# A count matrix and its transpose kept in DRAM as one byte an element instead of two, in a graph network kernel

**Profiler page.** The page is one execution under the profiler, slowest core; times in us unless marked ns, Lnnn a source line. Parts: engine busy times, 40 slices in busy tenths (PEclk is TensorE's granted clock), DMA queues, the critical chain, the costliest instruction groups (busy, mean ns, idle before and its releaser), DMA issues.

```text
span 5598.5 us, 59001 instructions
## 1 busy us (share of the span) xinstructions
PE 3676.9 (66%) x21633; PEld 3217.7 (57%) x21633; DVE 2308.9 (41%) x6179; ACT 2081.3 (37%) x3413; POOL 1760.2 (31%) x1745
## 2 busy tenths in 40 slices
PE   2655556545535655556767666686676489898998
PEld 1544445545435555556666666676665467777776
DVE  7755455545532222244445211142223344444445
ACT  1544445444433222343335422343234233333331
POOL 2000000000014455445555510000000677777770
PEclk9877778778767788878888888888888689999999
DMA  3656566565544444453333333323332367777775
GB/s 128 188 173 190 159 192 191 174 182 170 180 153 147 162 162 163 188 191 132 131 131 114 137 132 133 132 113 133 133 133 88 118 197 249 242 259 241 248 258 181
DMA packets 318981, 941.72 MB, mean 168 GB/s; under 512 B 97134, under 2 KB 172309, under 8 KB 303460
## 3 DMA queue, kind: packets, MB, share of 16 engines
q1 hardware_dynamic: 196346, 741.64, 36.0%
q0 software_dynamic: 107008, 136.32, 9.3%
q10 hardware_dynamic: 15338, 59.95, 3.3%
HBM read 655.60 MB, written 330.75 MB: 176 GB/s over the span
## 4 chain that ended last, share of the span: by engine, by line
DMA 42%; POOL 15%; SPq 14%; PE 8%; issue 6%; DVE 6%; ACT 6%; another core or an unknown queue 2%; ACTq 1%; DVEq 0%; POOLq 0%
DMA PAN<-counts 26%; POOL PAN L416 14%; SPq L809 12%; DMA PAN<-turned 9%; DMA counts<-BB 7%; PE PS L541 2%; SPq L815 2%; PE PS L1644 1%; ACT CX L469 1%; DVE CX L479 1%; ACT CX L466 1%; DVE CP L479 1%; ACT CP L469 1%; PE PS L524 1%
## 5 line engine op out<-in xcount | busy, mean ns | idle before, releaser
L416 POOL DMA_INDIRECT PAN<-table,src_i x832 | 813.8, 978 | 1388.2 <-DMA table<-DEG 1111.5
L541 PE MATMUL PS<-XR,BB 125*125 125x385 bf16 x2500 | 667.7, 358 | 635.1 <-ACT PAN L761 616.5
L880 POOL DMA_INDIRECT shares<-dst_f,spare x832 | 819.0, 984 | 829.4 <-DMA shares<-dst_f,spare 738.6
L634 PE MATMUL PS<-CX,XH 125*128 125x376 f32 x2000 | 562.5, 369 | 480.4 <-ACT CX L469 239.5
L541 PEld LDWEIGHTS PS<-XR,BB 125*125 125x125 bf16 x2500 | 369.8, 148 | 734.2 <-ACT PAN L761 629.3
L750 ACT ACTIVATE BB<-PS 125x1000 bf16<-125x1000 f32 (+1 forms) x350 | 425.3, 1215 | 730.8 <-DMA counts<-BB 666.5
L634 PEld LDWEIGHTS PS<-CX,XH 125*128 125x128 f32 x2000 | 382.7, 236 | 521.0 <-issue 472.7
L479 DVE CAST CX<-PAN 125x3125 fp32r<-125x3125 bf16 x80 | 230.5, 2882 | 857.9 <-DMA PAN<-counts 514.4
L543 PE MATMUL PS<-ident_h,BB 125*125 125x125 bf16 x2500 | 575.0, 230 | 0.0
L858 POOL DMA_DIRECT2D turned<-PAN x50 | 99.6, 1992 | 1414.1 <-ACT PAN L761 1414.1
L634 PE MATMUL PS<-CX,XL 125*128 125x376 f32 x2000 | 539.9, 357 | 0.0
(11 more groups left out here) (323 smaller groups left out, 6634.8 us busy)
## 6 DMA issues: line engine op xcount, KB each, us to landing
PAN<-counts SPq DMA_DIRECT2D x300, 762.9 KB
shares<-SSB SPq DMA_DIRECT2D x70, 1600.0 KB, 34.6
XP<-shares SPq DMA_DIRECT2D x50, 1600.0 KB
PAN<-shares SPq DMA_DIRECT2D x50, 1600.0 KB
counts<-BB SPq DMA_DIRECT2D x50, 1525.9 KB
turned<-PAN POOLq DMA_DIRECT2D x50, 1525.9 KB, 28.5
PAN<-turned SPq DMA_DIRECT2D x100, 762.9 KB
BB<-start_penalty SPq DMA_DIRECT2D x104, 512.0 KB, 5.0
```

The lines of the kernel that those rows point to most:

```text
L416: nc.gpsimd.indirect_dma_start(out=gbuf[g % 2][:, k, :], out_offset=None, in_=source, in_offset=bass.IndirectOffsetOnAxis(ap=src_i[:, t:t ...
L541: nc.tensor.matmul(agg_wide, count_tile[t % 2][:, j, :], x_wide[0:TN, j, :], start=(j == 0), stop=False)
L634: last = nc.tensor.matmul(wide_ps[b][h][:, 0:w], halves[part][0:TN, s * SUBJ + j, :], cast_tile(v)[:, j, lo:lo + w], start=(s == 0 and j = ...
L880: nc.gpsimd.indirect_dma_start(out=shares_flat, out_offset=bass.IndirectOffsetOnAxis(ap=share_at[:, t:t + 1], axis=0), in_=share[:, t:t + ...
```

**Old kernel.**

| | before |
|---|---|
| median of 3 runs | 5601.35 us (5581.36 to 5620.88) |
| profiled execution: its own time / its span | 5600.28 us / 5598.5 us |
| mean granted TensorE clock | 0.838 |
| PE busy | 3676.9 us (66%) |
| DVE busy | 2308.9 us (41%) |
| ACT busy | 2081.3 us (37%) |
| POOL busy | 1760.2 us (31%) |
| DMA traffic | 941.72 MB, mean 168 GB/s |
| chain that ended last, by line | DMA PAN<-counts 26%, POOL L416 14%, SPq L809 12%, DMA PAN<-turned 9%, DMA counts<-BB 7% |

**Task.**

```python
edge_index = jnp.stack([src, dst])
x = _layernorm(x + _L0_gnn_ref(x, edge_index, ...))
x = _layernorm(x + _L1_gnn_ref(x, edge_index, ...))
x = _layernorm(x + _L2_gnn_ref(x, edge_index, ...))
x = _layernorm(x + _L3_gnn_ref(x, edge_attr_128, src, dst, edge_weight, ...))
# L0, three times:
agg = jax.ops.segment_sum(h[src], dst, num_segments=n)
z = (h + agg) @ W1[i] + b1[i]      # then batch norm, relu, @ W2[i] + b2[i]
# L1, along the edges reversed:
summed = jax.ops.segment_sum(x[col], row, num_segments=n)
deg = jax.ops.segment_sum(jnp.ones((row.shape[0],), x.dtype), row, num_segments=n)
# L2:
msg_sum = jax.ops.segment_sum(x[src], dst, num_segments=n)
```

**Patch.**

`counts` and `turned` hold uint8 instead of bf16. Panels are loaded as bytes and cast from uint8 to fp32r. ScalarE evicts the transposed tile straight into uint8 stage buffers. The straight tile is still evicted as bf16, since the build's matmuls read it; GpSimd copies it to one of two new uint8 buffers, and SyncE's queue stores that. ScalarE now waits for that copy before it writes a tile's buffer again, where it waited for the store before. On GpSimd the copy of tile t stands ahead of the store of the transposed tile t - 1.

```diff
-        counts = nc.dram_tensor("counts", [NBLK, NSUB, 128, TW], BF16).ap()
-        turned = nc.dram_tensor("turned", [NBLK, 128, NBLK * TW], BF16).ap()
+        counts = nc.dram_tensor("counts", [NBLK, NSUB, 128, TW], U8).ap()
+        turned = nc.dram_tensor("turned", [NBLK, 128, NBLK * TW], U8).ap()
...
-        panel = [PAN[:, :].bitcast(BF16)[:, u * SUBJ * CJ:u * SUBJ * CJ + TW] for u in range(NPAN)]
+        panel = [PAN[:, 1600 * u:1600 * (u + 1)].bitcast(U8)[:, 0:TW] for u in range(NPAN)]
...
-        stage = [w.rearrange("p (s f) -> p s f", s=NBLK) for w in
-                 (PAN[0:TN, 0:TW].bitcast(BF16), PAN[0:TN, 3200:3200 + TW].bitcast(BF16))]
+        bytes_of = [PAN[0:TN, 1600 * u:1600 * (u + 1)].bitcast(U8)[:, 0:N].rearrange("p (s f) -> p s f", s=NBLK)
+                    for u in range(4)]
+        stage, count_bytes = bytes_of[0:2], bytes_of[2:4]
...
                 if m == 0 and t > 1:
                     act.wait_ge(agg_made, t - 1)
-                    act.wait_ge(tile_out[t % 2], 16 * (t // 2))
+                    act.wait_ge(bytes_made, t - 1)
...
             def store_tile(t):
-                sp.wait_ge(hot_kept, NHOT * (t + 1))
+                sp.wait_ge(bytes_made, t + 1)
                 at = t % TPB * BLK
                 sp.dma_start(counts[t // TPB, :, 0:TN, at:at + BLK].rearrange("s p f -> p s f"),
-                             count_tile[t % 2].rearrange("p (s k) d -> p s (k d)", s=NSUB)).then_inc(tile_out[t % 2], 16)
+                             count_bytes[t % 2]).then_inc(tile_out[t % 2], 16)
...
-            for t in range(NTILE):
+            def make_bytes(t):
+                pool.wait_ge(hot_kept, NHOT * (t + 1))
+                if t > 1:
+                    pool.wait_ge(tile_out[t % 2], 16 * (t // 2))
+                nc.gpsimd.tensor_copy(count_bytes[t % 2].rearrange("p s f -> p (s f)"),
+                                      count_tile[t % 2].rearrange("p j d -> p (j d)")).then_inc(bytes_made, 1)
+
+            def store_turned(t):
+                pool.wait_ge(turns_kept, NSUB * (t + 1))
+                pool.dma_start(turned[:, 0:TN, t * BLK:(t + 1) * BLK].rearrange("s p f -> p s f"), stage[t % 2]
+                               ).then_inc(turned_out[t % 2], 16)
+
+            for t in range(NTILE + 1):
+                if t < NTILE:
+                    make_bytes(t)
                 if t == 3:
                     pool.wait_ge(keys_kept, NBLK)
                     spare_places()
-                pool.wait_ge(turns_kept, NSUB * (t + 1))
-                pool.dma_start(turned[:, 0:TN, t * BLK:(t + 1) * BLK].rearrange("s p f -> p s f"), stage[t % 2]
-                               ).then_inc(turned_out[t % 2], 16)
+                if t:
+                    store_turned(t - 1)
```

More of the change, by code:

```diff
@@ L62, in build_program @@
 def build_program(nc, a, out):
-    F32, I32, BF16 = mybir.dt.float32, mybir.dt.int32, mybir.dt.bfloat16
+    F32, I32, BF16, U8 = mybir.dt.float32, mybir.dt.int32, mybir.dt.bfloat16, mybir.dt.uint8
     ALU, ACT, AX = mybir.AluOpType, mybir.ActivationFunctionType, mybir.AxisListType
@@ L269, in build_program @@
         turned_out = [sem(f"turned_out{u}") for u in range(2)]
+        bytes_made = sem("bytes_made")
         tile_out = [sem(f"tile_out{u}") for u in range(2)]
@@ L798, in act_build_rest @@
             act.wait_ge(blank_out, 16)
+            act.wait_ge(bytes_made, NTILE)
             act.sem_inc(shares_blank, ZBUILT)
```

**Effect.** The edit saved 25.7% of the run time.

The kernel with the change takes 4166.52 us (median of 8 runs, 4149.89 to 4180.62) against 5610.67 us before (8 runs, 5581.36 to 5628.11): ratio 0.7429, 95% interval 0.7409 to 0.7449. The profiled execution took 4159.10 us, its span is 4157.3 us.

The account below looks back on a forecast made before the run. Panel loads were taken to bound the four passes, and copy, issue and landing of the transposed store the build's period. 5600 - 450 (passes) - 200 (build) = 4950 us, 8 times in 10 between 4750 and 5220.

Parts of the forecast that it names:

- the four passes, bound by panel loads: Four dense passes: panel loads, about 5.8 us each, bound them; half the bytes gain 1.15 us on 390 panels, 450 us less.
- the build: Build of 50 count tiles: period falls from some 30 us to 22 to 34, likeliest 26: 200 us less.
- the last 1300 us: After the passes: the gathers there stay, with no gain forecast.
- TensorE's own time for a panel: Dense passes: TensorE, with the casts beside it, becomes the new bound at about 4.3 to 4.8 us a panel.
- rows of odd byte lengths would move no faster than double ones: Panel loads: passes gain nothing while the copy stretches the build to 34 us a tile: 5800 us; slower by over 1%: 0.04.
- copy (6 to 12 us): Build: GpSimd copy of 6250 elements before each transposed store, estimated at 6 to 12 us from VectorE's cast.
- issue (2 us): Build: issue of the transposed store, 2 us of the period after the copy.
- landing of the transposed store (14 to 20 us): Build: the transposed store lands in 14 to 20 us after the change, 28.5 us before.
- this chain must fit into one period: Build: stage buffer must be free one tile period later, so copy, issue and landing make the period, likeliest 26 us.
- a second pair of buffers takes the wait away: Build: second buffer pair removes ScalarE's wait of 13.3 us a tile for a straight store.
- GpSimd's scatter stayed: GpSimd's scatter: forecast to stay as it was, with no gain.

**Why the prediction was right in direction and too small.**

What was forecast: the four passes, bound by panel loads, would lose 450 us; the build 200 us; the last 1300 us nothing. Measured: the passes lost 1047 us, the build 396 us, the rest gained 3 us.

**The main cause.** Panel loads bound the passes, and half the bytes let TensorE run at its full clock and nearly without gaps in passes 2 to 4. When loads of 6250 bytes a row were put back into the finished kernel, with all else in bytes, it took 5219.75 us instead of 4166.52, the passes were 2625 us long again, and the granted clock in pass 4 fell from 1.00 to 0.84. So the passes' 1047 us, 73% of the gain, are the loads'. The part of the prediction that named this bound was right; what it made of the time was 450 us in place of 1047.

**The step that failed in the passes: TensorE's own time for a panel.** The prediction took it, with the casts beside it, as the new bound at 4.3 to 4.8 us, from a stretch of 40 matmuls in 8.6 us and from busy time over panels (4.1 us) in a stretch with a granted clock of 0.84; against a panel every 5.8 us that left 1.15 us to gain on each of 390 panels. Both were taken while TensorE starved. The 40 matmuls of 8.60 us, two panels, stand right behind a wait of 3.48 us for a cast. Here are three pairs of matmuls from the timeline of the kernel before: the first of these 40, one of the first panel and one of the second.

```profile
4277.81 0.86 PE L634 MATMUL PS<-CP,XH 125*128 125x376 f32 x2 [3.48 <-DVE CP L479]
...
4279.00 0.73 PE L634 MATMUL PS<-CP,XH 125*128 125x376 f32 x2
...
4284.51 0.46 PE L634 MATMUL PS<-CB,XH 125*128 125x376 f32 x2
```

The granted clock is 0.50 from 4278 to 4281 us, which is 1.2 GHz, and 1.00 from 4284 to 4287 us. The first 20 matmuls took 5.4 us (4277.81 to 4283.21), the next 20 took 3.2 us. In the kernel after, 200 in a row take 29.0 us, 5.8 us for 40. Fed, TensorE took 2.9 us for a panel, and about 3.1 us with the work between blocks of ten (31.1 us from one block to the next). The cost read in the starved stretch was itself partly a result of the starving. With 3.1 us in the sum, (5.8 - 3.1) us on 390 panels make 1050 us, and 1047 came. The casts did not bind: in the same stretch of pass 4 of the kernel after, VectorE was busy 106 of 216 us and ScalarE 123.

The Trainium skill, page "TensorE: Matmul & The Clock Gate", section "HAM oscillation", describes this: gaps between groups of matmuls let the clock fall, so that each group starts slow. The trace agrees: in stretches of passes 2 to 4 the granted clock is 0.83 to 0.84 before and 0.99 to 1.00 after, in pass 1 it is 0.81 and 0.89.

**What the load was really bound by.** The prediction saw 137 GB/s with the DMA engines a third busy, and did not ask why. By these runs a transfer of 125 rows used about 5/16 of the engines' time (0.32). With two bytes an element kept, but 128 rows loaded where 125 are used, the kernel took 4502.86 us, 1107 us less than before, with 0.79 of the engines busy and 257 GB/s in pass 4; its passes (1547 us) were as short as those of the byte kernel. So the bytes were one way to relieve this bound, not the only one. The fear that rows of odd byte lengths would move no faster than double ones was unfounded: 3125-byte rows ran at 129 GB/s, with TensorE as the bound, and 6250-byte rows had run at 133. The loads are still not far behind, since the queue of the panel loads has 32.0% of the engines' time in pass 4, about what it had before: at 133 GB/s a panel of 0.39 MB would take 2.9 us (an estimate), and TensorE takes 3.1 us.

**The build.** The time for one tile, the period, was forecast at 26 us as a chain: copy (6 to 12 us), issue (2 us) and landing of the transposed store (14 to 20 us). The terms measured 5.4, 2.0 and 18.8 us, 26.2 us in all, and yet the period was 22.2 us. The step that failed is the claim that this chain must fit into one period. The copy of a tile starts when its last part is evicted (785.79 us in one tile), but the next transposes came only 9.6 us after such a point (795.41 us), so the stage buffer is wanted a period and 9.6 us after the start of the copy, 31.8 us, and 26.2 us fit. ScalarE waited for the transposed store once in the whole build, 6.2 us.

What set the period in its place? In the kernel before it was the stores: from 400 to 1400 us 73% of the chain that ended last were SyncE's issues of zeros and the landing of straight stores. In the kernel after, VectorE was busy 95% of the time from 200 to 1200 us, with the time included for which the copy held it up, the chain ran over TensorE and VectorE, and the landing of stores had 2.5% of it. With most of the copy left out it lay on SyncE's queue again, at 20.9 us a tile. So two limits lie close together, the engines with the copy at 22.2 us and the stores at 20.9. The limit of the stores follows the bytes of a tile, stores and zeros together, but not strictly:

| kernel | MB a tile | us a tile | GB/s |
|---|---|---|---|
| before | 5.42 | 30.2 | 180 |
| transpose alone in bytes | 4.64 | 27.2 | 171 |
| after | 3.86 | 22.2 | 174 |
| after, most of the copy left out | 3.86 | 20.9 | 184 |

(MB a tile: 1.4 parts of zeros at 1.638 MB, and two stores of 1.5625 or 0.78125 MB.) The copy is not free: it holds up VectorE for its 5.4 us. But with most of it left out the period fell by only 1.3 us, to where the stores bound. The prediction's other claim, that a second pair of buffers takes the wait away, was wrong as a cause: with ScalarE made to wait for the straight store as before, the finished kernel took 4170.58 us, and the period was 22.5 us. The wait had become short with the bytes. Whether the rate of the stores is set by the DMA engines or by the depth of the queue, in which zeros stand before stores, was not tried and stays open, and so does what 128 rows in place of 125 would do for the build's stores.

**Right:** the passes bound by panel loads, and the last 1300 us unchanged (1312.4 against 1314.9 us). GpSimd's scatter stayed too, 1605 us from its first to its last operation before and 1574 us after. But before it ended 1039 us ahead of the passes, and now 22 us ahead of them (2820.6 against 2842.4 us), so it would end last if the passes became much shorter. That was not tried.

**What to carry to other kernels.**

An engine that starves shows a cost per item that is too high, because its clock falls in the gaps: price it from a stretch in which it never waits. To scale the busy time by the granted clock goes part of the way only: here 4.1 us at 0.84 make 3.4 us, and 3.1 us were measured. When loads bound a stage and the DMA share stands at a steady fraction such as 0.3, ask which part of the engines the transfer's outer size can use: here three rows more per load gave about what halving all its bytes gave. A wait that ends last names what to shorten, but with several streams in one set of queues its length depends on the bytes of the others too.

**What the runs showed of the hardware.**

- 125-row loads ran at a DMA share of 0.32 to 0.34 and 129 to 133 GB/s whether the rows had 3125 bytes (with TensorE as the bound) or 6250; 128-row loads of 6250 bytes reached 0.79 and 257 GB/s with TensorE as the bound.
- A GpSimd copy of 125x6250 bf16 to uint8 takes 5.4 us, and a VectorE one-hot operation (0.24 us) that started with it took 5.46 us. The Trainium skill, page "GPSIMD Engine Reference", section "Specifications", says that GpSimd's SBUF interfaces are shared with VectorE, with contention when VectorE runs in a mode of two ports or with two inputs from SBUF; this trace shows an operation delayed by the whole length of the copy.
- A cast of 125x3125 to fp32r costs the same from bf16 and from uint8, 2.88 us on VectorE and 2.81 us on ScalarE.
